# Rows of maxima straight into the query operand, and x normalised on ScalarE

### Which function is being tuned?

```python
def reference(x, WQ, WK, WV, WO, centroids, ln_g, ln_b, w1, b1, w2, b2):
    x = x + layernorm(attn(layernorm(x), WQ, WK, WV, WO))
    x = x + layernorm(experts(layernorm(x), centroids, ln_g, ln_b, w1, b1, w2, b2))
    return x

def attn(x, WQ, WK, WV, WO):
    Q = einsum('bsd,hkd->bhsk', x, WQ); K = ...; V = ...
    scores = where(causal, einsum('bhqd,bhkd->bhqk', Q, K) / sqrt(8), -inf)
    return einsum('bhsv,hdv->bsd', einsum('bhqk,bhkv->bhqv', softmax(scores), V), WO)
```

### What does the change do?

ScalarE copies the transposed maxima out of PSUM into `nmT`, 32 partitions of 128 values. Before, it stored them to HBM (`shift_rows`), and SyncE's queue loaded them from there into two partitions of `qaug`. Now one transfer of ScalarE's queue goes from `nmT` to `qaug`. SyncE's queue no longer has the rows. The normalised x of batches 3 and later is computed by ScalarE from a bias that VectorE prepares (`nbx`), at another place in the step.

```diff
-            def shift(b, half):
-                p = b.slot(RING)
-                sp.wait_ge(sh_w[half], b.times(16, 16))
-                if b.follows(RING):
-                    sp.wait_ge(s["st1_r"], b.times(NG, -NG * (RING - 1)))
-                sp.dma_start(qaug[SHIFT:P, p, 8 * half:8 * half + 8],
-                             sh_dram[p, half].rearrange("c (h t) -> c h t", t=SEQ)).then_inc(sh_in[half], 16)
...
             def step(i):                                   # SyncE
-                if b := at(i, 0):
-                    shift(b, 1)
                 if b := at(i, 2):
                     parts_out(b)
                 if b := at(i, 2):
                     parts_in(b)
-                if b := at(i, 1):
-                    shift(b, 0)
...
             def shift_out(b, half):                        # ScalarE
                 act.wait_ge(s["shT_r"], b.times(2, half + 1))
                 if b.follows(RING):
-                    act.wait_ge(sh_w[half], b.times(16, 16 * (1 - RING)))
+                    act.wait_ge(sh_in[half], b.times(16, 16 * (1 - RING)))
                 p = b.slot(RING)
                 a.activation(nmT[:, p, half], M[:, 0:P // 2].bitcast(BF16)[0:32, 0:P], ACT.Copy).then_inc(s["sh_d"], 1)
                 act.wait_ge(s["sh_d"], b.times(2, half + 1))
                 if b.follows(RING):
-                    act.wait_ge(sh_in[half], b.times(16, -16 * (RING - 1)))
-                act.dma_start(sh_dram[p, half].rearrange("c (r t) -> (c r) t", t=P), nmT[:, p, half])\
-                    .then_inc(sh_w[half], 16)
+                    act.wait_ge(s["st1_r"], b.times(NG, -NG * (RING - 1)))
+                act.dma_start(qaug[SHIFT:P, p, 8 * half:8 * half + 8].rearrange("c h (q t) -> c (h q) t", t=P),
+                              nmT[:, p, half]).then_inc(sh_in[half], 16)
...
+            def normalise_x(b):                            # ScalarE
+                n = next(n for n, (lo, hi) in enumerate(STATS) if lo <= 2 * b.k < hi)
+                act.wait_ge(s["nb_x"], n - 1)
+                act.wait_ge(s["xnT_r"], b.times(1, 1 - RING))
+                for t in (0, 1):
+                    src = b.pick(x_all, 1, 2, t).rearrange("p o d -> p (o d)")
+                    last = a.activation(xn[:, b.slot(RING), t], src, ACT.Identity, scale=b.pick(rsx, 1, 2, t),
+                                        bias=b.pick(nbx, 1, 2, t))
+                last.then_inc(s["xn_r"], 1)
...
                     shift_out(t, 1)                        # ScalarE, step
+                if new:
+                    normalise_x(new)
                 if old:
                     o_out(old, 1)
...
+            def x_bias(n):                                 # VectorE
+                lo, hi = STATS[n]
+                dve.wait_ge(s["rs_x"], n + 1)
+                v.scalar_tensor_tensor(out=nbx[:, lo:hi], in0=mvx[:, lo:hi, 0], scalar=-1.0, in1=rsx[:, lo:hi],
+                                       op0=ALU.mult, op1=ALU.mult).then_inc(s["nb_x"], 1)
...
-            dve.wait_ge(s["rs_x"], 3)
+            x_bias(2)
             def step(i):                                   # VectorE
-                if i.k in (3, 6):
-                    dve.wait_ge(s["rs_x"], 4 if i.k == 3 else 5)
...
-                if new:
-                    normalise_x(new)
+                if i.k in (1, 2):
+                    x_bias(i.k + 2)
```

More of the change, by code:

```diff
@@ L76, in sandwich_kernel @@
     qk_dram = nc.dram_tensor("qk_parts", (RING, 2, 3, DH, NH, SEQ), BF16, kind="Internal").ap()
-    sh_dram = nc.dram_tensor("shift_rows", (RING, 2, 2, 8 * SEQ), BF16, kind="Internal").ap()
     with ExitStack() as ctx:
@@ L109, in sandwich_kernel @@
         rsx = sb("rsx", [P, NT])
+        nbx = sb("nbx", [P, NT])
         stx = sb("stx", [P, NT, 6])
@@ L196, in sandwich_kernel @@
         names = ("w_attn w_cent w_ffn x_in x_next x_rest qzero kone ids_r consts pmem vmem vones "
-                 "st_x agg_x ve_x rs_x xn_r xnT_r xnT_d qk_r hi_d r1_d mid_d parts_d "
+                 "st_x agg_x ve_x rs_x nb_x xn_r xnT_r xnT_d qk_r hi_d r1_d mid_d parts_d "
                  "v_r v_d s_r red nm_hi nm_d shT_r sh_d st0_r st1_r exp0 exp1 sel0 sel1 pv o_ev "
@@ L205, in sandwich_kernel @@
         aug_in = [sem(f"aug_in{p}") for p in range(RING)]
-        sh_w = [sem(f"sh_w{h}") for h in (0, 1)]
         sh_in = [sem(f"sh_in{h}") for h in (0, 1)]
@@ L317, in _ @@
             parts_in(Nth(1))
-            shift(Nth(0), 0)
             def step(i):
-                if b := at(i, 0):
-                    shift(b, 1)
                 if b := at(i, 2):
@@ L1035, in _ @@
             x_variance(0)
+            def x_bias(n):
[3 more added lines that the diff above has]
+                                       op0=ALU.mult, op1=ALU.mult).then_inc(s["nb_x"], 1)
             def normalise_x(b):
                 p = b.slot(RING)
-                if b.follows(RING):
-                    dve.wait_ge(s["xnT_r"], b.times(1, 1 - RING))
                 for t in (0, 1):
```

### Where does the old version spend its time?

How to read it: one execution, slowest core, us unless ns; L and a number is a source line. 1 busy time by engine, 2 the same in 40 slices (tenths; PEclk the granted TensorE clock), 3 DMA queues, 4 the chain that set the end, 5 groups by cost and what they waited for, 6 DMA issues and landing times.

```text
span 510.9 us, 12304 instructions
## 1 busy us (share of the span) xinstructions
PE 376.0 (74%) x3706; PEld 298.7 (58%) x3737; DVE 355.9 (70%) x1304; ACT 249.9 (49%) x548; POOL 261.2 (51%) x388
## 2 busy tenths in 40 slices
PE   3278588696697977978879789498630988888860
PEld 2146366575575756756657567375420987777750
DVE  7569378586766867869678598487662577777770
ACT  2115255464455546555446455366201677777640
POOL 4703426344445454454454445447641177777773
PEclk9989799898988989989889799799755799999995
DMA  6744454351542524516335154302116566776500
GB/s 185 131 67 77 86 96 89 51 95 55 75 81 49 95 65 65 100 35 100 74 56 88 40 95 83 70 22 68 42 43 189 155 191 192 205 196 202 139 25 5
DMA packets 37873, 48.27 MB, mean 94 GB/s; under 512 B 8057, under 2 KB 27645, under 8 KB 36272
## 3 DMA queue, kind: packets, MB, share of 16 engines
q1 hardware_dynamic: 32864, 40.15, 37.8%
q0 software_dynamic: 2832, 6.53, 3.7%
q10 hardware_dynamic: 2112, 0.80, 0.9%
HBM read 33.31 MB, written 14.61 MB: 94 GB/s over the span
## 4 chain that ended last, share of the span: by engine, by line
PE 36%; DMA 27%; issue 16%; DVE 9%; SPq 4%; ACT 3%; POOL 2%; DVEq 1%; ACTq 1%; POOLq 0%
DMA shift_rows<-nmT 17%; DMA aug<-shift_rows 5%; PE ST L820 5%; PE O L841 4%; PE S L807 3%; PE S L980 3%; PE S L800 3%; PE M L868 2%; PE M L853 2%; PE O L993 2%; PE ST L829 2%; PE S L797 2%; DVE nmf L1063 2%; DMA aug<-qk_parts 2%; DMA qk_parts<-qkp 2%
## 5 line engine op out<-in xcount | busy, mean ns | idle before, releaser
L1063 DVE TENSOR_REDUCE nmf<-S 128x2 f32<-128x512 f32 (+1 forms) x192 | 130.9, 683 | 82.7 <-PE S L800 50.8
L587 ACT ACTIVATE p<-ST 128x1024 f32<-128x1024 f32 x64 | 65.7, 1026 | 51.0 <-PE ST L820 50.3
L414 POOL TENSOR_SCALAR_AFFINE_SELECT p<-p 128x512 f32<-128x512 f32 x64 | 40.9, 639 | 84.2 <-ACT p L587 83.8
L820 PE MATMUL ST<-aug 128*128 128x256 bf16 x256 | 42.0, 290 | 51.5 <-DMA aug<-shift_rows 51.5
L820 PEld LDWEIGHTS ST<-aug 128*128 128x128 bf16 x256 | 23.9, 102 | 57.2 <-DMA aug<-shift_rows 54.3
L807 PE MATMUL S<-aug 126*128 126x128 bf16 x512 | 52.8, 228 | 0.0
L506 POOL DMA_INDIRECT out_x<-vaug,x_all x39 | 41.3, 1060 | 19.3 <-issue 14.3
L418 POOL TENSOR_SCALAR_AFFINE_SELECT p<-p 128x512 f32<-128x512 f32 x64 | 41.4, 647 | 15.6 <-ACT p L591 13.1
L993 PE MATMUL O<-w_tab,vaug 128*128 x312 | 46.3, 288 | 1.5 <-DVE vaug L1365 1.2
L1365 DVE TENSOR_SCALAR vaug<-ST,col_tab 128x128 f32<-128x128 f32 x78 | 24.0, 347 | 31.2 <-PE ST L980 13.6
L841 PE MATMUL O<-p,vaug 128*32 128x256 f32 x512 | 44.5, 418 | 0.6 <-POOL p L414 0.6
(11 more groups left out here) (145 smaller groups left out, 894.3 us busy)
## 6 DMA issues: line engine op xcount, KB each, us to landing
w1s<-in_w1t SPq DMA_DIRECT2D x39, 256.0 KB
qk_parts<-qkp SPq DMA_DIRECT2D x16, 384.0 KB, 2.7
aug<-qk_parts SPq DMA_DIRECT2D x32, 192.0 KB
x_all<-xs_rows SPq DMA_DIRECT2D x39, 131.0 KB
aug<-qk_parts SPq DMA_DIRECT2D x32, 128.0 KB
aug<-qk_parts SPq DMA_DIRECT2D x32, 64.0 KB
w_tab<-in_w2t SPq DMA_DIRECT2D x8, 256.0 KB, 3.0
out_x<-vaug,x_all POOLq DMA_INDIRECT x39
```

Of the source, the lines that this page charges most:

```text
L414: g.affine_select(out=v, in_=v, compare_op=ALU.is_ge, fill=0.0, base=0, pattern=[[0, 4], [1, P]], channel_multiplier=-1).then_inc(s["sel0" ...
L587: a.activation(p0[:, gr % 2], ST0[:, :, :], ACT.Exp, scale=SCALE).then_inc(s["exp0"], 1)
L820: last = mm(ST0[:, j], kaug[:, p, h, 0:P], qaug[:, p, h], start=True, stop=True)
L1063: v.tensor_reduce(dst, S[:, n % 2].rearrange("p (j n) -> p j n", j=k), op=ALU.max, axis=AX_X, negate=True).then_inc(s["red"], 1)
```

### How fast was the old version?

| | |
|---|---|
| median of 3 runs | 517.47 us (516.87 to 519.03) |
| the profiled execution | 512.69 us, span 510.9 us |
| mean granted clock of TensorE | 0.893 |
| TensorE matmul busy | 376.0 us, 74% |
| VectorE busy | 355.9 us, 70% |
| ScalarE busy | 249.9 us, 49% |
| GpSimd busy | 261.2 us, 51% |

### Did it help?

Run time went down by 6.8%.

The changed kernel takes 478.88 us (median of 4 runs, 478.29 to 482.67) against 517.17 us before: a ratio of 0.9316, 95% interval 0.9209 to 0.9423. That is 38.3 us less.

A forecast was written before the change was run, and what follows sets the result against it. It took TensorE's wait for the row of maxima, and slow running behind it, as the bound. Second hop, less collision and clock, against VectorE as next limit, were put at 3 us for 15 steps: 472 us, range 452 to 498.

The forecast's parts named there:

- the forecast of 45 us: Attention stage: 3 us saved in each of 15 steps, 45 us of 517.5, giving 472 us.
- 3 us a step: Attention stage: the estimated net saving for each of 15 steps.
- its own terms (1.8, 1.7 and up to 2 us): Savings per attention step: second hop 1.8 us, most of the remaining 1.7 us wait, up to 2 us from half clock.
- The bound: Start of each attention step: TensorE waits for the row of maxima, 3.5 us each, then runs slowly behind the wait.
- The clock: TensorE behind each wait: 4 us at half the granted clock would give back up to 2 us a step.
- The second hop: The row's path in attention: dropping one of its two transfers alone gives 1.8 us a step.
- The parts move earlier and collide less with the row: SyncE's queue: without the row's load ahead, the parts go some microseconds earlier and collide less with the row.
- the rest of the wait: TensorE at step start: with less collision, the remaining 1.7 us of the wait goes mostly too.
- VectorE becomes the next limit: Attention step: VectorE, busy in most of the step, becomes the next limit once the wait is shortened.
- The price of the normalisation: Attention step: VectorE loses about 0.7 us of work a step to ScalarE, which has room.
- The strongest way to the other side: Earlier parts hit each step's second row and one transfer outlasts both hops: 1 us more a step, 532 us; slower 0.05.

### Why was the prediction right in its size, and where its steps failed?

The main cause: the row of maxima that starts each attention step goes to its place in one transfer instead of two, so that TensorE's waits for it fell from 51.5 to 22.2 us, and its matmuls, less often slowed behind such a wait, cost 13.5 us less. But the change is worth its 38.3 us only because the normalisation of x moved from VectorE to ScalarE as well. With the single transfer and the old normalisation the kernel took 497.95 us; with the old transfers and the new normalisation 517.16 us, no different from before (ratio 1.0033, interval 0.9977 to 1.0088); with both 478.88 us. One half of the change gives about 20 us (23 by its ratio of 0.9551), the other nothing, and the two together 38. That the forecast of 45 us came near is in part luck. Its 3 us a step was an estimate below its own terms (1.8, 1.7 and up to 2 us), and nothing worked out how far below. Above all it gave nothing to the move of the normalisation, while a third to a half of the gain came only with that move, by ending a meeting of VectorE with GpSimd that is told below.

- **The bound** was named rightly: TensorE waited at the start of a step for the row, and ran at half the granted clock behind the wait. Before, 140 to 144 us had a granted clock of 0.50, the 1.2 GHz level, after it had been busy for 0.23 of 4 us, while the 1.00 of full flow, which the rows cited for it do not show, stands from 124 to 136 us; after the change the steps between 120 and 192 us have a clock of 1.00. The clock was to give back up to 2 us a step; TensorE's matmuls took 13.5 us less in all, about 1 us a step.
- **The second hop, 1.8 us a step**, was about right. The store of 5.58 us and the load of 1.79 us became, in a step where TensorE still waits, one transfer of 5.78 us.
- **"The parts move earlier and collide less with the row"** failed as it was put. SyncE's queue was freed, but the store of the parts (of Q and K) then waited for GpSimd in every step between 60 and 300 us (157.1 us of waiting, 12 times), and in a step of 18 us it was issued 7.4 us ahead of the row, about where it had been (6.5 and 7.9 us in two steps before). With the store held behind the second row again the time was 486.42 us, so the freed queue gave about 7.5 us, in steps that begin late. The collision itself is real: with the loads of the parts cut to a sixteenth the waits for the row fell to 0.4 us and the time to 460.14 us. With GpSimd's computation of the third part moved forward by some 3 us they fell to 9.8 us, and the time to 473.7 us. So the rest of the wait, which was to go mostly, stayed for 22.2 us in all, more than the 7 us that are missing from the 45 forecast.
- **"VectorE becomes the next limit"** failed. In a step of the changed kernel without a wait for the row the chain runs through ScalarE's fixed order (exponentials, copy, issue of the transfer, normalisation, two copies) and then for some 12 us mostly through TensorE's matmuls; VectorE is busy in 15.3 of 18.0 us. The step keeps these 18.0 us when the row's traffic is taken away. VectorE did stand in the chain when the single transfer was tried with the old normalisation.
- **The price of the normalisation, 0.7 us a step on VectorE**, was mis-sized, and this hid a large part of the result. The pair took 0.59 us before because it fell into a gap of GpSimd's. With the single transfer and the normalisation left on VectorE, most pairs (eight of thirteen) fell into GpSimd's run of selections and took 2.6 to 2.7 us, with GpSimd busy in 2.54 of 2.62 us in one of them, and such a step was at least 19.5 us long instead of 18.0. Put on VectorE at a place where GpSimd is idle, the pair took 0.60 us and the kernel 484.56 us instead of 497.95 (479.05 to 491.05 against 490.27 to 498.99). By these medians, most of what ScalarE gave was not VectorE's time but the end of a meeting of two engines that the first half of the change had caused. The Trainium skill, "SBUF — State Buffer", section "Who interferes with whom", says that VectorE's `tensor_scalar` can enter a mode in which it contends with GpSimd for a shared pair of ports and one of the two blocks for a whole instruction; the traces agree that VectorE is held, with 340 ns for one instruction in the kernel before and up to 1,835 ns beside a busy GpSimd, but not that it is held for one instruction of GpSimd's only, as those took 0.63 us each. That the ports are the reason is shown by no run here.
- **The strongest way to the other side** was that a transfer from SBUF to two partitions would be slower than both hops. It was not: in the steps between 60 and 260 us whose chain of waits holds the transfer, it took 5.8 to 7.0 us, where both hops took 6.9 to 8.6 us, and beside the loads cut to a sixteenth it cost 0.4 us of waiting in the whole kernel. The other half of that case, that earlier parts collide with the second row, did not come about in the changed kernel, as the parts did not move earlier.

What stays open: why the kernel with the single transfer and the old normalisation scatters from 490.27 to 498.99 us, and whether the last 5.7 us between 484.56 and 478.88 are more than the scatter of those runs. In the profile they go with 6.1 us more of waiting for the row, and steps without a wait are not longer (17.9 us against 18.0).

### What carries over to other kernels?

When a wait is shortened, everything behind it moves, and an instruction that used to fall into another engine's gap may now meet that engine: compare the duration of the same instruction in both traces, not only the waits. Test the halves of a change alone and together, since here 20 us and nothing made 38. A freed queue helps only if its next instruction was waiting for that queue and not also for a slower producer.

### What did the runs show of the hardware that was not expected?

A VectorE instruction of 340 ns (`tensor_scalar` on 128x128 fp32, in the normalisation of x) took up to 1,835 ns beside GpSimd's selections, so across several of them, while GpSimd's own kept their 0.63 to 0.64 us.

A small transfer on ScalarE's queue is held by bulk loads on SyncE's: the row's transfers of 8 KB each cost TensorE 22.2 us of waiting in all beside the full loads of the parts, and 0.4 us beside a sixteenth of them. The Trainium skill, "DMA: Bandwidth & Descriptors", section "Issuing engines are not separate DMA queues", says that transfers from all engines share the same DMA engines and interleave; the two runs agree.

The issue of the row's transfer on ScalarE grew from a median of 308 ns to 621 ns when its destination became two partitions of `qaug` in place of the tensor in HBM, and that now stands in the chain of a step. Whether the finer pattern or the place of the destination is the reason, no run tells.
